# Edge softmax of a graph attention layer: a new layout of the scans, node work moved into the scores, slopes kept in PSUM

**Profiler page.** How to read it: one execution, slowest core, us unless ns; L and a number is a source line. 1 busy time by engine, 2 the same in 40 slices (tenths; PEclk the granted TensorE clock), 3 DMA queues, 4 the chain that set the end, 5 groups by cost and what they waited for, 6 DMA issues and landing times. The chain is left out here.

```text
span 2987.4 us, 62871 instructions
## 1 busy us (share of the span) xinstructions
PE 2252.5 (75%) x14851; PEld 1816.6 (61%) x14852; DVE 1728.9 (58%) x4191; ACT 1310.3 (44%) x3185; POOL 1426.8 (48%) x1442
## 2 busy tenths in 40 slices
PE   4889966677777599999544988998862788759970
PEld 3655533344444389999433878888851676649970
DVE  7789963333333633333376676776768677653326
ACT  6742223333332433443133666666642888333321
POOL 0000027777777033333114777777720899325530
PEclk9979976666665699999776687777866999679995
DMA  3310015633334411111214777777740888632215
GB/s 103 107 34 18 18 46 189 188 105 104 105 104 100 114 50 35 37 37 35 71 57 151 225 225 225 226 223 224 225 94 0 263 269 261 221 114 70 70 56 173
DMA packets 186280, 371.19 MB, mean 124 GB/s; under 512 B 31070, under 2 KB 71560, under 8 KB 185970
## 3 DMA queue, kind: packets, MB, share of 16 engines
q1 hardware_dynamic: 122764, 212.14, 21.2%
q0 software_dynamic: 53760, 148.67, 19.1%
q10 hardware_dynamic: 9702, 9.75, 1.0%
HBM read 278.62 MB, written 91.83 MB: 124 GB/s over the span
## 5 line engine op out<-in xcount | busy, mean ns | idle before, releaser
L1010 PE MATMUL sum_ps<-weightsL_w 128*128 128x256 f32 x880 | 385.2, 589 | 184.4 <-DMA weightsL_w<-y_gnn,sum_index 98.5
L943 POOL DMA_INDIRECT scores_rows<-h_gnn,scores_index x440 | 454.1, 1032 | 133.1 <-issue 123.8
L943 POOL DMA_INDIRECT weightsL_w<-y_gnn,sum_index x440 | 416.8, 947 | 132.7 <-issue 128.0
L1010 PEld LDWEIGHTS sum_ps<-weightsL_w 128*128 128x128 f32 x880 | 231.3, 289 | 338.1 <-issue 304.4
L1025 DVE TENSOR_TENSOR sums_acc<-sums_acc,sum_ps 128x256 f32 x440 | 185.4, 421 | 372.1 <-PE sum_ps L1010 329.5
L1993 PE MATMUL scores_diff_ps<-all_ident,scores_rows 128*128 128x128 f32 x880 | 328.6, 373 | 53.5 <-DMA scores_rows<-h_gnn,scores_index 50.2
L1995 PE MATMUL scores_diff_ps<-scores_minus,scores_node 128*128 128x128 bf16 x2640 | 357.4, 256 | 0.0
L1569 PE MATMUL expertsL_hid_ps<-sums_acc,expertsL_w 128*128 128x128 f32 x2816 | 335.8, 276 | 3.7 <-DVE sums_acc L1637 2.8
L1619 ACT ACTIVATE sums_acc<-expertsL_hid_ps,expertsL_b 128x128 f32<-128x128 f32 x704 | 197.6, 372 | 303.2 <-PE expertsL_hid_ps L1569 302.8
L1995 PEld LDWEIGHTS scores_diff_ps<-scores_minus,scores_node 128*128 128x128 bf16 x2640 | 312.5, 133 | 27.5
L1569 PEld LDWEIGHTS expertsL_hid_ps<-sums_acc,expertsL_w 128*128 128x128 f32 x2816 | 325.6, 193 | 4.3 <-issue 4.1
(11 more groups left out here) (427 smaller groups left out, 4112.3 us busy)
## 6 DMA issues: line engine op xcount, KB each, us to landing
saved_gnn<-scores_rows SPq DMA_DIRECT2D x220, 264.0 KB
sum_rows<-saved_gnn SPq DMA_DIRECT2D x220, 264.0 KB, 3.2
weightsL_w<-in_L_ffn_W SPq DMA_DIRECT2D x16, 1024.0 KB, 9.3
weightsL_w<-in_L_ffn_w SPq DMA_DIRECT2D x32, 512.0 KB, 10.0
scores_lanes<-slot_lanes SPq DMA_DIRECT2D x44, 320.0 KB, 5.1
sort_low_b<-low_lanes SPq DMA_DIRECT2D x32, 416.0 KB, 4.5
combineL_ys<-ys_L SPq DMA_DIRECT2D x48, 256.0 KB, 2.8
weightsL_w<-y_gnn,sum_index POOLq DMA_INDIRECT x440, 2.8
```

Of the source, the lines that this page charges most:

```text
L943: pool.indirect_dma_start(out=self.rows[s] if isinstance(self.rows, list) else self.rows[:, s, :], out_offset=None, in_=table[:, :], in_of ...
L1010: last = nc.tensor.matmul(ps[s % banks][:, 0:D], pick[h][:, s % HALF, :], g.rows[s], start=True, stop=True)
```

**Timings so far.**

| what | value |
|---|---|
| median of the timed runs | 2990.97 us (2987.53 to 2991.27, 3 runs) |
| the profiled execution's own time | 2989.12 us |
| span of its profile | 2987.4 us |
| busy share of TensorE products, VectorE, ScalarE, GpSimd | 75%, 58%, 44%, 48% |
| mean granted TensorE clock | 0.802 |

**Computes.**

```python
h = jnp.einsum('ni,hio->nho', x, W)
hs = h[src]
hd = h[dst]
diff = hd - hs
lin = (jnp.einsum('ehd,hd->eh', hs, a1) + jnp.einsum('ehd,hd->eh', hd, a2) + jnp.einsum('ehd,hd->eh', diff, a3)
       + jnp.einsum('ehd,hd->eh', jnp.abs(diff), a4) + jnp.einsum('ehd,hd->eh', hs * hd, a5))
alpha = jnp.where(lin > 0, lin, 0.2 * lin)
mx = jax.ops.segment_max(alpha, src, num_segments=n)
e = jnp.exp(alpha - mx[src])
s = jax.ops.segment_sum(e, src, num_segments=n)
att = e / (s[src] + 1e-16)
out = jax.ops.segment_sum(att[..., None] * hd, src, num_segments=n)
```

**Modification.**

`score` now lies by head first, and after 28 transposes each partition holds 28 consecutive chunks of one head, 3584 slots in a row, so that 16 partitions (groups) make up a head. One forward and one backward scan run over the whole row; the backward one takes the forward one's result, so it leaves the full maximum of each node within the row. What crosses from a partition to the next is joined on the 128 edge values in one partition, turned back into a column, and added to the parts of a row that hold its first or its last node. Subtraction and exponential run in seven blocks of 512, and the exponential writes a new tile, `weight`, in the old layout.

The node numbers in that layout (`node_t`) and the marks where they change (`change`) are made at the start of `scores`, by ScalarE, TensorE and VectorE, ahead of its loop. In the loop the slopes are written to the PSUM bank of the differences in place of an SBUF tile, the product is two instructions in place of one, and the leaky slope is applied as scores are kept. The node numbers are made with a factor of 129 in place of 128 for a tile.

```diff
--- before.py
+++ after.py
@@ -31,6 +31,7 @@
 HPART = HD // KD
 HROW = D + HEADS
 PLACES = 16
+GROUPS = P // HEADS
 SOME = 4
 DEPTH = 4
 PIECE = 13
...
-                nc.vector.scalar_tensor_tensor(e["slot_node"][:, :], tile_f[:, :], float(P), e["slot_src"][:, :], ALU.mult, ALU.add).then_inc(end, 1)
+                nc.vector.scalar_tensor_tensor(e["slot_node"][:, :], tile_f[:, :], float(P + 1), e["slot_src"][:, :], ALU.mult, ALU.add).then_inc(end, 1)
                 ve.wait_ge(end, 1)
 
             @block.scalar
@@ -1915,7 +1916,7 @@
                         ve.drain()
 
 
-def scores(nc, c, e, split, h_d, saved_d, slot_d, coef, score):
+def scores(nc, c, e, split, h_d, saved_d, slot_d, coef, score, node_t, change):
 
 
 
@@ -1924,23 +1925,36 @@
     turns = Q // SLOTS
     HP = HALF // 2
     PARTS = 3
-    W = PARTS * HEADS
+    WP = PARTS * HEADS
     with Names(nc, "scores") as m:
         g = Gather(m, HROW, parts=(EARLY, HALF - EARLY))
         lanes = m.sb("lanes", [P, 2, HALF * P], FP16)
         minus = m.sb("minus", [P, 2, HALF * P], BF16)
         node = m.sb("node", [P, PAIRS, 2, PARTS, HROW], BF16)
         size = m.sb("size", [P, HP, 2, KD, P])
-        slope = m.sb("slope", [P, HP, 2, KD, P])
         joint = m.sb("joint", [P, HP, 2, P])
         ends = m.sb("ends", [P, 2, HALF, HEADS])
         total = m.sb("total", [P, HALF, HEADS])
+        centre = m.sb("centre", [P, 1])
+        W = QP * HEADS
+        NB = W // 512
+        IN = 512 // P
         diff_ps = [m.ps(f"diff_ps{s}") for s in range(HP)]
         sum_ps = [m.ps(f"sum_ps{s}") for s in range(2)]
         lanes_in = [m.sem(f"lanes_in{s}") for s in range(2)]
         saved = [[m.sem(f"saved{s}{part}") for part in range(2)] for s in range(2)]
         minus_ready, staged, diffed, absed, sized, joined, reduced, kept, tick = (
             m.sem(n) for n in ("minus_ready", "staged", "diffed", "absed", "sized", "joined", "reduced", "kept", "tick"))
...
+        nodes = e["slot_node"][:, :].rearrange("p (g b) -> p b g", g=GROUPS)
+        by_chunk = score[:, :].rearrange("p (h q) -> p q h", h=HEADS)
+
+        def by_block(n):
+            return size[:, n % HP, :, :, :].rearrange("p j f e -> p (j f e)")
+
+        def halves(p):
+
+            return diff_ps[p % HP][:, :].rearrange("p (j f e) -> p j f e", j=2, f=KD)
 
         def chunk(row, f):
 
@@ -1984,7 +1998,7 @@
                         pe.wait_ge(minus_ready, 2 + 2 * i + p // HP + 1)
                     pe.wait_ge(g.landed[p], 32 * i + 32)
                     pe.wait_ge(staged, PAIRS * i + p + 1)
-                    pe.wait_ge(absed, PAIRS * i + p + 1)
+                    pe.wait_ge(joined, PAIRS * i + p + 1)
                     pe.sem_inc(tick, 1)
                     for j in range(2):
                         s = 2 * p + j
@@ -2003,11 +2017,19 @@
                     pe.sem_inc(tick, 1)
                     for j in range(2):
                         s, half = 2 * p + j, p // HP
-                        out = sum_ps[half][:, s % HALF * W:(s % HALF + 1) * W]
+                        out = sum_ps[half][:, s % HALF * WP:(s % HALF + 1) * WP]
                         nc.tensor.matmul(out, minus[:, half, s % HALF * P:(s % HALF + 1) * P], node[:, p, j, :, D:HROW], start=True, stop=False)
                         last = nc.tensor.matmul(out, joint[:, p % HP, j, :], c["by_head"][:, :], start=False, stop=True)
                     last.then_inc(reduced, 1)
 
+                for n in range(NB):
+                    pe.wait_ge(spread_out, n + 1)
+                    if n >= HP:
+                        pe.wait_ge(named, n - HP + 1)
+                    for i in range(IN):
+                        last = nc.tensor.transpose(diff_ps[n % HP][:, i * P:(i + 1) * P], by_block(n)[:, i * P:(i + 1) * P], c["ident"][:, :])
+                    last.then_inc(nodes_turned, 1)
+                pe.wait_ge(named, NB)
                 lead = 3
                 pe.sem_inc(reduced, PAIRS)
                 for p in range(lead):
@@ -2023,6 +2045,17 @@
 
             @block.scalar
             def _(act):
+                act.wait_ge(centred, 1)
+                for n in range(NB):
+                    if n >= HP:
+                        act.wait_ge(nodes_turned, n - HP + 1)
+                    nc.scalar.activation(by_block(n).rearrange("p (b h g) -> p b h g", h=HEADS, g=GROUPS),
+                                         nodes[:, n * IN:(n + 1) * IN, :].unsqueeze(2).to_broadcast([P, IN, HEADS, GROUPS]), ACT.Copy).then_inc(spread_out, 1)
+                    if n >= 1:
+                        act.wait_ge(nodes_turned, n)
+                        nc.scalar.activation(node_t[:, (n - 1) * 512:n * 512], diff_ps[(n - 1) % HP][:, :], ACT.Identity, bias=centre[:, 0:1]).then_inc(named, 1)
+                act.wait_ge(nodes_turned, NB)
+                nc.scalar.activation(node_t[:, (NB - 1) * 512:], diff_ps[(NB - 1) % HP][:, :], ACT.Identity, bias=centre[:, 0:1]).then_inc(named, 1)
                 act.sem_inc(absed, HP)
 
                 def release(i, f, part):
@@ -2046,7 +2079,7 @@
                         act.wait_ge(absed, HP + PAIRS * i + p + 1)
                         act.sem_inc(tick, 1)
                         for f in range(KD):
-                            last = nc.scalar.activation(slope[:, p % HP, :, f, :], size[:, p % HP, :, f, :], ACT.Identity,
+                            last = nc.scalar.activation(halves(p)[:, :, f, :], size[:, p % HP, :, f, :], ACT.Identity,
                                                         bias=coef[:, 0, f:f + 1], scale=coef[:, 1, f:f + 1])
                         last.then_inc(sized, 1)
 
@@ -2059,11 +2092,13 @@
             def _(ve):
                 def keep(half, f):
                     ve.wait_ge(reduced, PAIRS + half * HP + HP)
-                    nc.vector.tensor_reduce(total[:, :, :], sum_ps[f][:, 0:HALF * W].rearrange("p (s k h) -> p s h k", h=HEADS, k=PARTS), AX, ALU.add)
+                    nc.vector.tensor_reduce(total[:, :, :], sum_ps[f][:, 0:HALF * WP].rearrange("p (s k h) -> p s h k", h=HEADS, k=PARTS), AX, ALU.add)
                     ve.drain()
                     ve.wait_ge(g.freed, 4 + 2 * half + 2)
-                    nc.vector.tensor_tensor(score[:, bass.ds(half * (HALF * HEADS), HALF * HEADS)].rearrange("p (s h) -> p s h", h=HEADS),
-                                            total[:, :, :], ends[:, f, :, :], ALU.add).then_inc(kept, 1)
+                    nc.vector.tensor_tensor(total[:, :, :], total[:, :, :], ends[:, f, :, :], ALU.add).then_inc(kept, 1)
+                    ve.drain()
+                    nc.vector.scalar_tensor_tensor(by_chunk[:, bass.ds(half * HALF, HALF), :],
+                                                   total[:, :, :], SLOPE, total[:, :, :], ALU.mult, ALU.max)
 
                 def choose(i, f):
                     ve.wait_ge(lanes_in[f], 16 * i + 16)
@@ -2078,13 +2113,13 @@
 
                 def multiply(i, p):
                     ve.wait_ge(sized, PAIRS * i + p + 1)
-                    mine = size[:, p % HP, :, :, :]
-                    nc.vector.tensor_tensor(mine, mine, slope[:, p % HP, :, :, :], ALU.mult)
+                    nc.vector.tensor_tensor(size[:, p % HP, :, 0, :], size[:, p % HP, :, 0, :], halves(p)[:, :, 0, :], ALU.mult)
+                    nc.vector.tensor_tensor(halves(p)[:, :, 1, :], size[:, p % HP, :, 1, :], halves(p)[:, :, 1, :], ALU.mult)
 
                 def join(i, p):
                     ve.drain()
                     ve.wait_ge(reduced, PAIRS - HP + PAIRS * i + p + 1)
-                    nc.vector.tensor_tensor(joint[:, p % HP, :, :], size[:, p % HP, :, 0, :], size[:, p % HP, :, 1, :], ALU.add).then_inc(joined, 1)
+                    nc.vector.tensor_tensor(joint[:, p % HP, :, :], size[:, p % HP, :, 0, :], halves(p)[:, :, 1, :], ALU.add).then_inc(joined, 1)
 
                 def half(i, f, first=False, last=False):
 
@@ -2104,7 +2139,8 @@
                                 stage(nxt, other * HP + q, tiles)
                         join(i, f * HP + p)
 
-                nc.vector.memset(score[:, Q * HEADS:], 0.0)
+                nc.vector.memset(centre[:, :], -float((P + 1) * BINS // 2)).then_inc(centred, 1)
+                nc.vector.memset(by_chunk[:, Q:, :], 0.0)
                 ve.sem_inc(g.freed, 4)
                 ve.sem_inc(kept, 2)
                 ve.sem_inc(minus_ready, 2)
@@ -2113,6 +2149,11 @@
                 choose(0, 0)
                 for p in range(HP):
                     stage(0, p, tiles)
+                ve.wait_ge(named, NB)
+                nc.vector.tensor_tensor(change[:, 1:W], node_t[:, 1:W], node_t[:, 0:W - 1], ALU.not_equal)
+                nc.vector.memset(change[:, 0:W + 1:W], NEG)
+                ve.drain()
+                nc.vector.tensor_scalar(change[:, 1:W], change[:, 1:W], NEG, None, ALU.mult)
                 for f in range(2):
                     half(0, f, first=True)
                 with ve.Fori(1, turns - 1) as i:
```

(159 more changed lines are left out.)

44 lines of the change are left out of this document (1 added, 43 removed).

**Forecast.** The prediction took VectorE to bound the softmax and GpSimd's gathers the loop of the scores. From 2991 us it took 62 for the softmax and added 2 for the scores and node work: 2931 us, range 2910 to 2950.

**Effect.** Run time went down by 1.4%.

The changed kernel takes 2952.15 us in the median (2941.88 to 2953.18, 6 runs) against 2991.12 us for the kernel before in the same 6 rounds: a ratio of 0.9864, with a 95% interval of 0.9849 to 0.9878. It is faster by 39 us; the forecast was 60, and the time lies 2 us above the range. The profiled execution took 2949.26 us.

A forecast was written before the change was run, and what follows sets the result against it.

The forecast's parts named there:

- The softmax: Stage between the scores and the sums, bounded by VectorE: 107.1 us rebuilt as 45 us, a gain of 62.
- A mark over 3584 values: In the softmax, the marks for a row's first node and for its last node: 2.0 us each.
- the first transposed block: In the softmax, listed with the mark for a row's first node: about 2 us.
- the join in one partition: In the softmax, some 14 instructions on 128 values with drains and two trips through TensorE: 6 us.
- the forward scan: In the softmax, seven blocks read from PSUM: 7.6 us plus about 1 for starts and drains.
- the seven blocks: In the softmax, each two instructions of 0.61 us and a subtraction of 0.69: 14 us with drains.
- The node work ahead of the scores: Before the scores' loop: delays ScalarE's first step by 4 to 8 us, mostly absorbed by twenty gathers; charged 1 us.
- The loop of the scores: GpSimd's gathers bound it; the second product adds about 0.16 us a pair where VectorE waited, so 1 us shows.
- strongest way to slower: In the scores, PSUM products and later row freeing delay GpSimd 0.3 us a pair: 66 us lost, 2995; slower overall 0.04.

**Why the prediction was wrong in the scores and right in the softmax.**

**The softmax: right in the total, by terms that cancelled.** The forecast rebuilt the new stage from the old one's rows as 45 us in place of 107.1, and it took 45.2. The terms missed in both directions. A mark over 3584 values cost 1.15 and 1.13 us where 2.0 was charged, on 16-bit operands, and the 2 us charged for the first transposed block did not show, since the mark covered it; the join in one partition took 5.0 us (2254.1 to 2259.1) against 6; the forward scan took 9.4 us against 8.6; and the seven blocks took 17.7 us against 14, since an addition with maximum took 0.75 us against 0.61, and the subtraction through a strided view of the scores 1.12 us against 0.69. That these misses cancelled, none of them over 4 us, was luck.

**The node work ahead of the scores: right, for the reason given.** It was said to be absorbed by the first twenty gathers, which run before rows must be freed, at a charge of 1 us. It delayed ScalarE's first step by 8.6 us, a little more than the 4 to 8 forecast, and the 41st gather began 1.6 us earlier than before. Part of that is the shorter gathers; with the slopes back in SBUF, where a gather takes what it took before, the 41st began 0.5 us later than before.

**The loop of the scores: wrong.** The step that failed: VectorE waited in the loop, so its longer work would show in the last pairs alone, at 1 us; and the drain and the leaky slope that the change adds to the loop were charged nothing. The loop took 20.4 us longer from the 41st to the last of the 440 gathers, all along it: 14.0 us a half turn (ten gathers, five pairs of chunks) where it took 13.5. VectorE's idle time was not slack. It stands in a ring: VectorE's join releases TensorE's sums, TensorE's differences release ScalarE, and ScalarE frees the rows that GpSimd gathers into. In the kernel before, TensorE was busy for 473.7 of the 537 us of that stretch, waited 56.1 for VectorE's join and only 5.6 for gathered rows, so the ring had hardly more margin than the gathers; GpSimd's own list of waits held the other sign, 5.4 us for ScalarE's frees among its 120.5 us idle between 1640 and 2180 us. The change adds 0.43 us a half turn for the drain and the leaky slope, and 0.06 us a pair for the product (0.75 us for the two instructions from start to end against 0.69 for the one; the forecast had 0.16, and its own figures give 0.15). TensorE's wait for the join then grew from 56.1 to 74.8 us, and GpSimd's waits for freed rows from 5.4 to 51.6.

**The main cause, shown.** The kernel is 39 us faster because the new layout of the scans made the softmax stage 62.0 us shorter (45.2 us in place of 107.1), and it missed the forecast because that stage began 20.3 us later, behind a slower loop of the scores. The loop lost this time to VectorE's added instructions. With the leaky slope alone moved back to the softmax the kernel took 2930.5 us, with the product alone in one instruction 2928.1, with both 2922.4, all with the slopes still in PSUM, against 2952.2 for the change; the ratios to the kernel before are 0.9791, 0.9781, 0.9763 and 0.9864, with intervals of 0.0017 or less to each side. The rival, that the PSUM bank is held too long, falls: with the slopes in SBUF and the bank freed early the kernel took 2936.8 us, slower than the 2922.4 of the variant that holds it, and in the change none of TensorE's waits stands at the differences, where a held bank would show. A lower clock of TensorE is not the cause either, since its mean granted clock in the loop was 0.77 before and after. But the loop follows it now: in stretches of 50 gathers the half turn took 13.4 to 13.6 us at a granted clock of 0.78 and above and 14.1 to 14.7 at 0.77 and below, where it had taken 13.3 to 13.7 before, at 0.67 as at 0.85.

**What the strongest way to slower had right.** The forecast's strongest way to slower was that products through PSUM and the later freeing of rows hold GpSimd up by 0.3 us a pair, to 2995 us. GpSimd was held up by later freeing of rows; measured were 0.1 us a pair (0.5 us a half turn of five pairs). Its cause was in part another, the leaky slope, which the sum did not charge at all.

**A gain that the forecast left out.** With the product's second operand in PSUM a gather took 972 ns in place of 1032, 26.6 us less over 440. In the change GpSimd spent that time, and more, waiting for freed rows. Where VectorE's added instructions were taken out again, the slopes in PSUM were worth 14.5 us (2922.4 against 2936.8 with the slopes in SBUF, where the gathers took 1038 ns and GpSimd waited only 5.5 us for freed rows). That is net of what else goes with them, such as ScalarE's slope, which took 0.56 us into PSUM and 0.59 into SBUF.

**What stays open.** Each of the two edits alone gave back more than its instructions take (25 us against 15, 22 us net of 4.3 against 19), and both gave 30. Either edit, and both together, took the same 11 us off TensorE's wait for the join (74.8 us to 64), so this share does not add up. With one product the profiled loop ran at the change's granted clock, 0.77, and was 14 us shorter; with the leaky slope moved, and with both, it ran at 0.80, and 17 and 20 us of the 28 and 30 gained there are TensorE's shorter busy time. Whether the edits raised the clock or it came by chance no run shows, as the change was not timed in the same rounds as the variants.

**What to carry to other kernels.**

An engine's idle time is slack only if what it waits for does not wait, a few steps on, for that engine. Here TensorE's list of waits told it before the change: it was busy, or waiting for VectorE, in 530 of 537 us. A few short waits of the bounding engine for another may be a sign of the same; one kernel does not show that they always are. Work moved out of a serial stage into a loop costs nothing only while that loop keeps a margin, so count added instructions and drains a turn against that margin, not against the busy share. Here the leaky slope, 4.3 us in the serial stage and 0.43 us a half turn in the loop, gave back 22 us net when it was moved out of the loop again.

**What the runs showed of the hardware that was not expected.**

An indirect gather issued by GpSimd took longer while VectorE multiplied two SBUF tensors. In the kernel before, the gathers that overlapped the product by more than 0.2 us (210 of 440) took 1.10 us in the mean and the others 0.97; in the kernel after, where one operand lies in PSUM, it was 0.97 both for those beside the first of the two products and for the others, and with the slopes put back into SBUF the mean of all was 1038 ns again. The Trainium skill, in SBUF — State Buffer, section Who interferes with whom, says that a VectorE instruction with two SBUF inputs contends with a GpSimd instruction that reads SBUF, and that one with at most one SBUF input, outside the modes that use both ports, does not. For the product these means agree. VectorE's join shows no such effect, though it adds two SBUF inputs (of 128x256) where the product is one instruction: with the product in one instruction, the slopes in PSUM and the leaky slope in the softmax, the 149 gathers that overlapped it by more than 0.2 us took 0.97 us, and so did the others. Why it does not is open.

One gather took 3.12 us, three times the others, and one took 3.12 to 3.13 us in each of the four kernels timed afterwards. In the changed kernel it began at 1616.43, while VectorE marked the changes of node in two instructions on 16-bit data that ran from 1616.23 to 1619.44, and it ended at 1619.55. The same section of the Trainium skill says that whichever of the two engines comes second is blocked for the whole instruction when VectorE runs in a mode that uses both ports. The gather's end, 0.11 us behind VectorE's in all five kernels, fits a block of this kind, but it began before the second of the two instructions, and no run shows which of the two held it.
